# Conditioned state-space block on eight cores: gate columns, shift rows, W1's first piece and the carry, each put at another place

## Chip, cores and metric

The program runs on 8 cores of one Trainium2 chip (trn2), the same instructions on each core with other data. The metric is the device time in microseconds of the slowest core; lower is better. Engines are named as in the profile: PE is TensorE (PEld its weight loads), DVE is VectorE, ACT is ScalarE, POOL is GpSimd, SP is the engine whose queue issues most of the DMAs.

## The reference, cut to what matters

```python
mod = t @ Wm + bm                                   # [B, 6D]; t is the condition
shift_a, scale_a, gate_a, shift_ff, scale_ff, gate_ff = split(mod, 6)
y_mod = ln(y) * (1 + scale_a) + shift_a
...
Bu = einsum('bld,pd->blp', y_mod, B_bar)            # complex, 128 states
xs = associative_scan((Lam_bar, Bu), axis=1)        # x_l = Lam_bar * x_(l-1) + Bu_l
a_y = 2 * einsum('blp,dp->bld', xs, C).real + D_diag * y_mod
y = y + gate_a * a_y
scale_c, shift_c = split(t @ Wc + bc, 2)
y_norm = ln(y) * (1 + scale_c) + shift_c
h = gelu((y_norm * (1 + scale_ff) + shift_ff) @ W1 + b1)
out = y + gate_ff * (h @ W2 + b2)
```

Four sequences of 1024 tokens, D = 512, 128 complex states, hidden width 2048, all float32.

## The kernel before

**Tiling.** Each sequence is split over two cores, 512 tokens each, and a core works in two halves of 256 tokens (`HALVES`, `HTOK`). The order of every engine is written out by hand: five blocks (`sync`, `gpsimd`, `tensor`, `scalar`, `vector`), each a straight list of instructions with semaphore waits between the engines. Nothing is scheduled, so an instruction that waits holds all that stands behind it on its engine.

**The recurrence.** The complex scan is done as a rotation, a real scan and a rotation back. `own_b_product(h, c)` on PE makes the real (c = 0) and imaginary (c = 1) products of half h. On DVE `rotate_real(h)` and `rotate_imag(h)` multiply them by tables of cosines and sines, `rotate_sum(h)` adds, `recur(h)` scans, `real_states(h)` and `minus_im_states(h)` rotate back into `z`. The C products on PE (line 683) take `z`. The second half's scan starts from state columns `st(10)`, `st(11)`, which `carry()` makes from the last column of the first half's scan: four DVE instructions on tensors 128x1, and only `recur(1)` reads them. What the tokens before this core's contribute comes from the prefix products (`pre_b_products`, line 556) and sums on DVE.

**Modulation columns.** `t @ Wm` for one part is four matmuls of 32 rows (`mod_rows`, line 576: S1 is the shift, GA the gate), a copy of the rows by ACT, four transposes (`turn_rows`, line 600) and a short sum on DVE (`strip_sums`, line 1086). From the gate's columns come `dcol` and the semaphore `skip_ready`; ACT scales C by them (`c_nat`) and then makes the skip input (`skip_input`, written to `pre_u`), for the skip products on PE (line 678). The four parts for the feed-forward input (`FF_MODS`: F1, A2, S2, SF) are one group of matmuls on PE (`ff_modulations`, line 610), which waits until all four have been loaded. After it come a copy by ACT, a transposition (line 618), the transposition of the normalized tokens (`turn_y`, line 690), three short DVE instructions on `mcol` and `par`, and then the feed-forward input `u2`, `u_hi`, `u_lo` on DVE and ACT (`ff_input`, the rows `u<-bank,par`).

**Feed-forward.** Each float32 product is made of three: high and low parts of both operands. ACT copies the high part of a weight piece (`w1_hi`, line 804), and the low part is a subtraction of two SBUF tensors: `split_w1(f)` on POOL (line 440), `split_w2(f)` on DVE (line 974, rows `w_lo<-w_raw,w_hi`). The loop runs over steps; step s has the W1 products of input f (lines 725, 726, 734) and the W2 products of step s - 2 (lines 540 to 542). In each step ACT makes GELU and `h_hi`, and DVE makes `h_lo`. PE's W1 products of step s begin with

```python
                if step >= LAG:
                    pe.wait_ge(h_lo_done, step - LAG + 1)
```

with LAG = 2, so step 3 waits for the `h_lo` of steps 0 and 1. The second half's recurrence runs between the steps on DVE: `rotate_real(1)` in step 0, behind that step's `h_lo` and `split_w2`, `rotate_imag(1)` in step 1, and so on. POOL begins the splits f = 2 to 5 when all four `u_lo` of the first half are done (`u2_lo_done`), and makes one more in each step.

**Loads.** SP issues them in one list; near its middle stand the FF modulations' weights of 1024 KB each, with the first 128 columns of W1's first group (256 KB, `w1_first_loaded`) ahead of the last of them (SF), and the group's other columns (768 KB, `w1_loaded[0]`) behind it.

In the profile each float32 matmul shows as two instructions.

Of the kernel before, what the change touches and what calls it, by code (L numbers as in the profile page):

```python
# [23 lines left out]
P = 128  # L24
# [3 lines left out]
TOK = LEN // PER_SEQ  # L28
# [5 lines left out]
KD = D // P  # L34
# [68 lines left out]
def build(nc, gate_row, x_in, prefix_in, cond_in, cond_row_in, small_in, mod_in, rows_in, b_in, c_in, w1_in, w2_in, out):  # L103
    with ExitStack() as ctx:
# [244 lines left out]
        @block.sync  # L349
        def _(sp):  # L350
            def load_mod(c):
                sp.dma_start(mod_w[:, c], mod_in[c]).then_inc(mod_loaded[c], 16)

            def load_w1(g):
                sp.dma_start(w1_raw[g][:], w1_in[g]).then_inc(w1_loaded[g], 16)

            def load_w2(g):
                part = slice(g * GROUP, (g + 1) * GROUP)
                sp.dma_start(w2_raw[:, part], w2_in[:, part]).then_inc(w2_loaded[g], 16)

            sp.dma_start(small[:], small_in).then_inc(small_loaded, 16)
            for i in range(TILES):
                sp.dma_start(prefix[:, i], prefix_in[i]).then_inc(prefix_loaded[i], 16)
            sp.dma_start(cond[:], cond_in).then_inc(cond_loaded, 16)
            load_mod(A1)
            sp.dma_start(b_raw[:], b_in).then_inc(b_loaded, 16)
            for i in range(TILES):
                sp.dma_start(x[:, i], x_in[i]).then_inc(x_loaded[i], 16)
            load_mod(S1)
            load_mod(GA)  # L370
            sp.dma_start(c_nat[:], c_in).then_inc(c_loaded, 16)
            for c in FF_MODS[:-1]:
                load_mod(c)
            sp.dma_start(w1_raw[0][:, :, 0:P], w1_in[0, :, :, 0:P]).then_inc(w1_first_loaded, 16)
            load_mod(FF_MODS[-1])
            sp.dma_start(w1_raw[0][:, :, P:TOK], w1_in[0, :, :, P:TOK]).then_inc(w1_loaded[0], 16)

            sp.wait_ge(a1_rows_done, 2)
            load_w2(0)
            load_w1(1)  # L380
            sp.wait_ge(s1_rows_done, 1)
            load_w2(1)
            load_w1(2)
            sp.wait_ge(gate_rows_done, 1)
            load_w2(2)
            sp.dma_start(cond_row[:], cond_row_in).then_inc(cond_row_loaded, 16)
            sp.wait_ge(b_done, 2 * HALVES)
            sp.dma_start(b_raw[:].rearrange("p k c s -> p (k c s)"), mod_in[GF, :, 0:2 * D]).then_inc(ff_gate_loaded[0], 16)


            sp.wait_ge(prefix_summed, 1)
            sp.wait_ge(out_table_ready, 1)
            sp.wait_ge(rotated_in, HALVES)
            load_w1(3)
            sp.wait_ge(ff_rows_done, 1)
            load_w2(3)

            sp.dma_start(row_b2[:], rows_in).then_inc(b2_loaded, 16)
            sp.wait_ge(c_done, TILES)
            sp.dma_start(c_gated[:].rearrange("p c d -> p (c d)"), mod_in[GF, :, 2 * D:4 * D])\  # L400
                .then_inc(ff_gate_loaded[1], 16)
            sp.wait_ge(ff_col_ready, 1)
            sp.dma_start(gate_row, params(GF)).then_inc(ff_col_stored, 16)
            sp.wait_ge(ff_col_stored, 16)
            sp.dma_start(ff_row[:], gate_row.rearrange("p k -> (p k)").unsqueeze(0).to_broadcast([P, D]))\
                .then_inc(ff_row_ready, 16)
            for n, (i, cols) in enumerate(PIECES):
                if n not in STORED_BY_ACT:
                    sp.wait_ge(y_out[n], 1)
                    sp.dma_start(out[i, :, cols], x[:, i, cols]).then_inc(y_stored[n], 16)  # L410
            for n in range(len(PIECES)):
                sp.wait_ge(y_stored[n], 16)

        @block.gpsimd
        def _(pool):
# [95 lines left out]
                    .then_inc(w1_split, count)  # L511

            pool.wait_ge(minus_im_ready, 1)
            split_w1(0)
            pool.wait_ge(y_normed, HTILES)
            for f in range(1, W1_BEFORE_INPUT):
                split_w1(f)
            pool.wait_ge(u2_lo_done, KD)
            for f in range(W1_BEFORE_INPUT, GROUP):
# [18 lines left out]
        def _(pe):  # L538
# [13 lines left out]
            def pre_b_products(k):  # L552

                for c in range(2):
                    pe.wait_ge(pre_u_ready, max(k, c) + 1)
                    last = nc.tensor.matmul(bank[PRE_B[c]][:], b_raw[:, k, c], pre_u[:, k],
                                            start=(k == 0), stop=(k == KD - 1))
                    if k == KD - 1:
                        last.then_inc(pre_b_done, 1)
# [75 lines left out]
                nc.tensor.transpose(pre_bank(k)[:, tile(1)], prefix[:, 1, tile(k)], unit).then_inc(pre_last_turned, 1)  # L635
            a1_turn(1)
            pe.wait_ge(b_loaded, 16)
            for k in range(KD - 1):
                pre_b_products(k)
            pe.wait_ge(pre_u_ready, KD)  # L640
            mod_rows(S1, S1_BANKS[0], s1_rows_done)
            pre_b_products(KD - 1)
            pe.wait_ge(a1_ready, 2)
            pe.wait_ge(s1_rows_copied, 1)
            turn_rows(S1_BANKS[1], s1_cols_turned)
# [148 lines left out]
        def _(act):  # L794
# [94 lines left out]

            def split_w1(f, count=1):  # L890
                g, part = f // GROUP, slice(f % GROUP * P, (f % GROUP + count) * P)
                act.wait_ge(w1_first_loaded if f < 1 else w1_loaded[g], 16)
                copy(w1_hi[g][:, :, part], w1_raw[g][:, :, part]).then_inc(w1_hi_done, count)

            def skip_input(h):
# [62 lines left out]
        def _(dve):  # L958
# [208 lines left out]
            for part in range(2):  # L1167
# [4 lines left out]
                if part == 0:  # L1172
# [1 line left out]
                    side(stt(out_c[:], cos[:], GAIN_RE, part_c[:], ALU.mult, ALU.subtract))  # L1174
                    dve.wait_ge(gain_scaled, 2)
                    stt(out_s[:], sin[:], GAIN_RE, part_s[:], ALU.mult, ALU.add).then_inc(out_table_ready, 1)
            dve.wait_ge(gate_cols_turned, 1)
            strip_sums(GA, GATE_BANKS[1])
            then(add(dcol[:, 0:KD], mods(GA), bias(GA)))
            mul(dcol[:, KD:2 * KD], dcol[:, 0:KD], d_col).then_inc(skip_ready, 1)  # L1180
            side(sub(st(8), st(0), st(3)))
            stt(st(9), st(2), -1.0, st(1), ALU.mult, ALU.subtract).then_inc(prefix_summed, 1)
            dve.wait_ge(prefix_summed, 1)
# [13 lines left out]
            def rotate_imag(h):  # L1197

                part = half(h)
                dve.wait_ge(b_done, 2 * h + 2)  # L1200
                side(mul(z[:, 2, part], own_b(h, 1), sin[:]))
                side(mul(z[:, 3, part], own_b(h, 1), cos[:]))
                if h == 0:
                    dve.wait_ge(dve_step, steps[0] - 2)
                    side(stt(st(8), shift_b(1), MINUS_SUM_S, st(8), ALU.mult, ALU.add))
                    side(stt(st(9), shift_b(1), MINUS_SUM_C, st(9), ALU.mult, ALU.add))

# [41 lines left out]
                sub(z[:, 3, part], z[:, 3, part], part_s[:]).then_inc(minus_im_ready, 1)  # L1249

            rotate_real(0)
            rotate_imag(0)
            rotate_sum(0)
            recur(0)
            dve.wait_ge(out_table_ready, 1)
            real_states(0)
            minus_im_states(0)
            carry()

            def second(h):  # L1260
                return slice(2 * TILES + h * HTILES, 2 * TILES + (h + 1) * HTILES)
# [74 lines left out]
            for step in range(STEPS):  # L1336
                dve.wait_ge(h_hi_done, step + 1)
                low(h_low(step), hidden(step), h_high(step)).then_inc(h_lo_done, 1)
                if step + W2_AHEAD < FT:
                    split_w2(step + W2_AHEAD)  # L1340

                if step == STATES_SECOND_AT:
                    rotate_real(1)
                if step == STATES_SECOND_AT + 1:
                    rotate_imag(1)
                if step == STATES_SECOND_AT + 2:
                    rotate_sum(1)
                if step == STATES_SECOND_AT + 3:
                    recur(1)
                if step == STATES_SECOND_AT + 4:  # L1350
                    real_states(1)
                if step == STATES_SECOND_AT + 5:
                    minus_im_states(1)
                if step == NORM_SECOND_AT:
                    for i in range(HTILES, TILES):
                        residual(i)
                if step == NORM_SECOND_AT + 1:
                    second_moments(1)
                    rsqrt(second(1), 0, 5)
                if step == NORM_SECOND_AT + 2:  # L1360
                    rsqrt(second(1), 5)
                    second_normalize(1)
                if step == INPUT_SECOND_AT:
                    ff_input(1)
                if step == INPUT_SECOND_AT + 1:
                    ff_input_lo(1)
                if step == FF_MOD_AT:
                    dve.wait_ge(cond_row_loaded, 16)
                if FF_MOD_AT <= step < FF_MOD_AT + KD:
                    ff_gate(step - FF_MOD_AT)  # L1370
                if step == FF_MOD_AT + KD:
                    dve.wait_ge(mod_dve, 1)
                    add(params(GF), mods(GF), bias(GF)).then_inc(ff_col_ready, 1)

                if GATES_AT <= step < GATES_AT + HTILES:
                    n = step - GATES_AT
                    dve.wait_ge(ff_row_ready, 16)
                    dve.wait_ge(y_biased, HALVES)
                    gate(n)
                    add_residual(n)  # L1380
# [61 lines left out]
```

## Time and profile before

| what | value |
|---|---|
| time, median of 3 runs (lowest to highest) | 150.02 us (149.75 to 150.03) |
| the profiled execution's own time | 150.57 us |
| its span, slowest core (all cores) | 148.8 us (147.0 to 148.8) |
| PE busy | 137.4 us, 92% of the span, 824 instructions |
| DVE busy | 94.0 us, 63%, 265 instructions |
| ACT busy | 70.9 us, 48%, 154 instructions |
| POOL busy | 42.8 us, 29%, 74 instructions |

The span runs from the first to the last instruction of a core; the time of an execution holds some 1.8 us more. "Busy" counts an instruction from its start to its end on the engine, also where it stands still in between.

### The profile page before, as it was taken

Reading aid. Unit: us, or ns where it says so; the run is one execution under the profiler, and the core shown is the slowest. Engines: PE = TensorE matmul, PEld = TensorE weight load, DVE = VectorE, ACT = ScalarE, POOL = GpSimd, SP = SyncE. Lnnn points to the kernel's source line nnn. Section 1 sums busy time; section 2 is a strip of 40 time slices with the busy share of each in tenths; the row PEclk is TensorE's granted clock in tenths of the full one; section 3 lists DMA queues with packets and bytes.
Section 4 is the critical chain, followed back from the end, with each engine's and each line's share of the span. In section 5 each row is a group of like instructions: output and inputs, shape, how many; then the busy total and the mean of one; then the engine's idle time right before and its main releaser. Section 6 shows DMA issues by size and latency. Waiting matters only on the chain.

```text
span 148.8 us, 2324 instructions; the slowest of 8 cores (147.0 to 148.8 us)
## 1 busy us (share of the span) xinstructions
PE 137.4 (92%) x824; PEld 111.0 (75%) x824; DVE 94.0 (63%) x265; ACT 70.9 (48%) x154; POOL 42.8 (29%) x74
## 2 busy tenths in 40 slices
PE   2997889999997999999999999999999999999980
PEld 2985424688325989883998998888899899899850
DVE  1978988969998799999799478242231111451162
ACT  3296618788315887743375595432133232232300
POOL 2370683200303496453036430000000079000021
PEclk9999999999999999999999999999999999999999
DMA  7799999999999997894500000000001700021004
GB/s 124 222 273 280 349 366 356 325 302 308 365 339 322 346 322 188 228 282 127 119 22 0 4 0 0 0 0 4 0 0 4 62 10 0 0 82 62 0 0 141
DMA packets 6539, 22.07 MB, mean 148 GB/s; under 512 B 768, under 2 KB 2560, under 8 KB 4736
## 3 DMA queue, kind: packets, MB, share of 16 engines
q1 hardware_dynamic: 6384, 21.80, 48.7%
q8 instruction: 6, 0.10, 0.3%
q10 hardware_dynamic: 144, 0.13, 0.3%
q14 instruction: 5, 0.04, 0.1%
HBM read 20.87 MB, written 1.05 MB: 147 GB/s over the span
## 4 chain that ended last, share of the span: by engine, by line
PE 59%; DVE 14%; ACT 2%; issue 1%; ACTq 0%
PE bank L725 9%; PE bank L726 9%; PE bank L734 9%; PE bank L540 8%; PE bank L541 8%; PE bank L542 8%; DVE z L974 4%; PE bank L683 4%; DVE w_lo L974 3%; PE bank L610 2%; DVE z L1222 2%; DVE x L974 2%; DVE h_lo L974 1%; DVE par L974 1%; PE bank L690 1%
## 5 line engine op out<-in xcount | busy, mean ns | idle before, releaser
L974 DVE TENSOR_TENSOR h_lo<-bank,h_hi 128x256 fp32r<-128x256 f32 (+1 forms) x29 | 12.8, 440 | 40.8 <-ACT h_hi L804 40.8
L440 POOL TENSOR_TENSOR w_lo<-w_raw,w_hi 128x512 fp32r<-128x512 f32 x16 | 21.9, 1380 | 39.5 <-ACT w_hi L804 30.4
L725 PE MATMUL bank<-u_hi,w_hi 128*128 128x256 f32 (+1 forms) x120 | 31.8, 295 | 0.8 <-ACT u_hi L810 0.7
L726 PE MATMUL bank<-u_hi,w_lo 128*128 128x256 f32 (+1 forms) x120 | 31.1, 290 | 0.0
L804 ACT ACTIVATE h_hi<-bank 128x256 fp32r<-128x256 f32 (+1 forms) x29 | 11.6, 399 | 29.3 <-PE bank L542 29.2
L725 PEld LDWEIGHTS bank<-u_hi,w_hi 128*128 128x128 f32 x120 | 22.8, 190 | 3.0 <-issue 1.3
L540 PE MATMUL bank<-w_hi,h_hi 128*128 128x512 f32 x62 | 24.5, 394 | 0.0
L541 PE MATMUL bank<-w_lo,h_hi 128*128 128x512 f32 x62 | 24.4, 394 | 0.0
L542 PE MATMUL bank<-w_hi,h_lo 128*128 128x512 f32 x62 | 24.1, 389 | 0.0
L726 PEld LDWEIGHTS bank<-u_hi,w_lo 128*128 128x128 f32 x120 | 22.9, 191 | 1.4 <-issue 0.2
L938 ACT ACTIVATE bank<-bank,small 128x256 f32<-128x256 f32 (+1 forms) x30 | 13.9, 463 | 20.8 <-PE bank L734 20.8
L804 ACT ACTIVATE w_hi<-w_raw 128x512 fp32r<-128x512 f32 x32 | 18.6, 625 | 4.5 <-DMA w_raw<-h_w 4.5
L734 PE MATMUL bank<-u_lo,w_hi 128*128 128x256 f32 (+1 forms) x120 | 20.0, 290 | 0.0
L734 PEld LDWEIGHTS bank<-u_lo,w_hi 128*128 128x128 f32 x120 | 16.9, 192 | 0.3
L974 DVE TENSOR_TENSOR w_lo<-w_raw,w_hi 128x512 fp32r<-128x512 f32 x16 | 15.1, 946 | 0.5
L542 PEld LDWEIGHTS bank<-w_hi,h_lo 128*128 128x128 f32 x62 | 11.7, 188 | 2.6
L540 PEld LDWEIGHTS bank<-w_hi,h_hi 128*128 128x128 f32 x62 | 11.7, 189 | 1.7
L541 PEld LDWEIGHTS bank<-w_lo,h_hi 128*128 128x128 f32 x62 | 11.7, 189 | 1.5
L623 PE MATMUL bank<-small 128*128 128x128 f32 x56 | 7.9, 314 | 2.9 <-DMA small<-h_small 2.9
L434 POOL TENSOR_TENSOR row_b<-ff_row,row_b 128x512 f32<-128x512 f32 x1 | 1.3, 1288 | 31.4 <-DMA ff_row<-ff_gate_row 31.4
L623 PEld LDWEIGHTS bank<-small 128*128 128x128 f32 x56 | 7.7, 166 | 2.9 <-DMA small<-h_small 2.9
L683 PE MATMUL bank<-c_gated,z 128*128 128x512 f32 x16 | 7.7, 610 | 0.4 <-DVE z L974 0.3
(171 smaller groups left out, 185.0 us busy)
## 6 DMA issues: line engine op xcount, KB each, us to landing
mod_w<-h_mod SPq DMA_DIRECT2D x7, 1024.0 KB, 20.0
w_raw<-h_w SPq DMA_DIRECT2D x7, 1024.0 KB, 19.5
prefix<-h_prefix SPq DMA_DIRECT2D x4, 256.0 KB, 4.5
x<-h_x SPq DMA_DIRECT2D x4, 256.0 KB, 11.9
w_raw<-h_w SPq DMA_DIRECT2D x1, 768.0 KB, 20.9
b_raw<-h_b SPq DMA_DIRECT2D x1, 512.0 KB, 10.6
c_nat<-h_c SPq DMA_DIRECT2D x1, 512.0 KB, 17.5
b_raw<-h_mod SPq DMA_DIRECT2D x1, 512.0 KB, 12.7
```

Source lines behind the costliest of these rows:

```text
L440: return nc.gpsimd.tensor_tensor(o, a, b, ALU.subtract)
L540: nc.tensor.matmul(dst, w_hi, v_hi, start=first, stop=False)
L541: nc.tensor.matmul(dst, w_hi, v_lo, start=False, stop=False)
L542: return nc.tensor.matmul(dst, w_lo, v_hi, start=False, stop=last)
L623: nc.tensor.transpose(bank[A1_BANKS[0][1]][:, tile(n % KD)], unit, unit)
L683: last = nc.tensor.matmul(tile_bank(i)[:], z[:, 2 + c, tile(i)], c_gated[:, c], start=False, stop=(c == 1))
L725: nc.tensor.matmul(hidden(step), w1_hi[g][:, k, part], u_hi[:, k, tokens(step)], start=(j == 0), stop=False)
L726: nc.tensor.matmul(hidden(step), w1_lo[g][:, k, part], u_hi[:, k, tokens(step)], start=False, stop=False)
L734: last = nc.tensor.matmul(hidden(step), w1_hi[g][:, k, part], u_lo[:, k, tokens(step)], start=False, stop=(j == KD - 1))
L804: return nc.scalar.activation(o, a, ACT.Copy)
L938: nc.scalar.activation(hidden(step), hidden(step), ACT.Gelu_apprx_tanh, bias=small[:, SM_B1 + f:SM_B1 + f + 1]).then_inc(gelu_done, 1)
L974: return nc.vector.tensor_tensor(o, a, b, op)
```

## The change

Five edits. (1) On PE the four matmuls for the shift's rows stand one prefix product later: behind seven of the eight, where they stood behind six. (2) On DVE the sum of the gate's columns, with `dcol` and `skip_ready`, stands behind `rotate_real(0)`; a `settle()` in `rotate_imag(0)` takes the place of a wait that counted instructions. (3) The first piece of W1's first group holds 256 columns (512 KB) and the rest 256 (512 KB); ACT's splits of f = 0 and f = 1 both wait for the first piece. (4) POOL makes the splits of f = 0 and f = 1 one behind the other; f = 1 no longer waits for `y_normed`. (5) `carry()` stands behind `rotate_real(1)` in step 0 of the feed-forward loop, and no more behind `minus_im_states(0)`.

```diff
@@ sync
-            sp.dma_start(w1_raw[0][:, :, 0:P], w1_in[0, :, :, 0:P]).then_inc(w1_first_loaded, 16)
+            first = slice(0, W1_BEFORE_INPUT * P)
+            sp.dma_start(w1_raw[0][:, :, first], w1_in[0, :, :, first]).then_inc(w1_first_loaded, 16)
             load_mod(FF_MODS[-1])
-            sp.dma_start(w1_raw[0][:, :, P:TOK], w1_in[0, :, :, P:TOK]).then_inc(w1_loaded[0], 16)
+            rest = slice(W1_BEFORE_INPUT * P, TOK)
+            sp.dma_start(w1_raw[0][:, :, rest], w1_in[0, :, :, rest]).then_inc(w1_loaded[0], 16)
@@ gpsimd
             pool.wait_ge(minus_im_ready, 1)
-            split_w1(0)
-            pool.wait_ge(y_normed, HTILES)
-            for f in range(1, W1_BEFORE_INPUT):
+            for f in range(W1_BEFORE_INPUT):
                 split_w1(f)
@@ tensor, pre_b_products
                 for c in range(2):
+                    if (k, c) == (KD - 1, 1):
+                        pe.wait_ge(pre_u_ready, KD)
+                        mod_rows(S1, S1_BANKS[0], s1_rows_done)
                     pe.wait_ge(pre_u_ready, max(k, c) + 1)
@@ tensor
-            for k in range(KD - 1):
+            for k in range(KD):
                 pre_b_products(k)
-            pe.wait_ge(pre_u_ready, KD)
-            mod_rows(S1, S1_BANKS[0], s1_rows_done)
-            pre_b_products(KD - 1)
@@ scalar, split_w1
-                act.wait_ge(w1_first_loaded if f < 1 else w1_loaded[g], 16)
+                act.wait_ge(w1_first_loaded if f < W1_BEFORE_INPUT else w1_loaded[g], 16)
@@ vector
-            dve.wait_ge(gate_cols_turned, 1)
-            strip_sums(GA, GATE_BANKS[1])
-            then(add(dcol[:, 0:KD], mods(GA), bias(GA)))
-            mul(dcol[:, KD:2 * KD], dcol[:, 0:KD], d_col).then_inc(skip_ready, 1)
+            settle()
             side(sub(st(8), st(0), st(3)))
@@ vector, rotate_imag
-                    dve.wait_ge(dve_step, steps[0] - 2)
+                    settle()
@@ vector
             rotate_real(0)
+            dve.wait_ge(gate_cols_turned, 1)
+            strip_sums(GA, GATE_BANKS[1])
+            then(add(dcol[:, 0:KD], mods(GA), bias(GA)))
+            mul(dcol[:, KD:2 * KD], dcol[:, 0:KD], d_col).then_inc(skip_ready, 1)
             rotate_imag(0)
...
             minus_im_states(0)
-            carry()
@@ vector, the loop over steps
                 if step == STATES_SECOND_AT:
                     rotate_real(1)
+                    carry()
```

`carry()`, which is moved as it is:

```python
                side(mul(st(6), z1, sin[:, last_of]))
                then(mul(st(7), z0, sin[:, last_of]))
                side(stt(st(10), z0, cos[:, last_of], st(6), ALU.mult, ALU.add))
                side(stt(st(11), z1, cos[:, last_of], st(7), ALU.mult, ALU.subtract))
```

DVE in steps 0 and 1 of the feed-forward loop, as it stands now after the change: `h_lo` and `w_lo` of step 0, the two instructions of `rotate_real(1)`, then the next step.

```order
L974 TENSOR_TENSOR h_lo<-bank,h_hi 128x256
L974 TENSOR_TENSOR w_lo<-w_raw,w_hi 128x512
L974 TENSOR_TENSOR z<-bank,cos 128x256
L974 TENSOR_TENSOR z<-bank,sin 128x256
L974 TENSOR_TENSOR state<-z,sin 128x1 x2
L986 SCALAR_TENSOR_TENSOR state<-z,cos,state 128x1 x2
L974 TENSOR_TENSOR h_lo<-bank,h_hi 128x256
L974 TENSOR_TENSOR w_lo<-w_raw,w_hi 128x512
```

The two `state` rows are the carry; it stands between `rotate_real(1)` and the `h_lo` of step 1, which before followed `rotate_real(1)` directly.

DVE around the first half's rotation, as a difference (`mcol` and `dcol` are the gate's columns, `state` the state columns, `z<-bank` the rotations):

```order
 L986 SCALAR_TENSOR_TENSOR z,state<-bank,pre_s 128x512
-L1086 TENSOR_REDUCE mcol<-bank 128x4
-L974 TENSOR_TENSOR dcol<-mcol,small 128x4
-L974 TENSOR_TENSOR dcol<-dcol,small 128x4
 L974 TENSOR_TENSOR state<-state 128x1
 L986 SCALAR_TENSOR_TENSOR state<-state 128x1
...
 L974 TENSOR_TENSOR z<-bank,sin 128x256
 L986 SCALAR_TENSOR_TENSOR state<-bank,col,state 128x1 x2
+L1086 TENSOR_REDUCE mcol<-bank 128x4
+L974 TENSOR_TENSOR dcol<-mcol,small 128x4
+L974 TENSOR_TENSOR dcol<-dcol,small 128x4
 L974 TENSOR_TENSOR z<-bank,sin 128x256
```

The three instructions on the gate's columns have moved from ahead of the first rotation to behind its real part.

PE at the prefix products after the change (`pre_u` is the prefix input; the rows `bank<-mod_w,cond 32x512` are the shift's; before, the counts of the rows `bank<-pre_u,b_raw` around them were 6 and 2):

```order
L638 MATMUL bank<-small,prefix 128x128 x4
L597 MATMUL bank<-small,ff_rows 128x128 x2
L559 MATMUL bank<-pre_u,b_raw 128x512 x7
L579 MATMUL bank<-mod_w,cond 32x512 x4
L559 MATMUL bank<-pre_u,b_raw 128x512
L603 MATMUL bank<-small,ff_rows 128x128 x4
```

One product of two has moved ahead of the shift's rows.

## Rows read from the trace of the kernel before

**Rows 1.** Spans and mean granted TensorE clock of two cores.

```profile
core 1: 148.8 us, clock 1.000
core 5: 148.4 us, clock 0.994
```

**Rows 2.** Core 1, 48.4 to 68.6 and 68.6 to 143 together: us, busy us by engine.

```profile
sum 94.60, PE 94.44 PEld 82.94 DVE 51.44 ACT 42.98 POOL 25.45; mean PE 47.22 PEld 41.47 DVE 25.72 ACT 21.49 POOL 12.73
```

**Rows 3.** Timeline of PE, core 1, 37 to 48.4: start, us, instructions.

```profile
37.50 3.88 PE L683 MATMUL bank<-c_gated,z 128*128 128x512 f32 x8 [0.33 <-DVE z L974]
41.31 3.64 PE L610 MATMUL bank<-mod_w,cond 128*32 128x512 f32 x32
...
48.32 0.36 PE L725 MATMUL bank<-u_hi,w_hi 128*128 128x256 f32 x1 [0.69 <-ACT u_hi L810]
```

**Rows 4.** Timeline of DVE, core 1, 46 to 48.

```profile
46.58 0.73 DVE L974 TENSOR_TENSOR par<-mcol 128x4 f32<-128x4 f32 x1
...
47.62 0.54 DVE L989 TENSOR_SCALAR u<-bank,par 128x256 f32<-128x256 f32 x1
```

**Rows 5.** Timelines of PE and DVE, core 6, same place.

```profile
40.21 3.64 PE L610 MATMUL bank<-mod_w,cond 128*32 128x512 f32 x32 [0.29 <-DMA mod_w<-h_mod]
...
46.19 0.54 DVE L989 TENSOR_SCALAR u<-bank,par 128x256 f32<-128x256 f32 x1
```

**Rows 6.** SP's issues of W1's first piece, SF and W1's rest, core 1.

```profile
12.00 0.62 SPq L374 DMA_DIRECT2D w_raw<-h_w  x1
12.66 9.28 SPq L352 DMA_DIRECT2D mod_w<-h_mod  x1
21.98 1.06 SPq L376 DMA_DIRECT2D w_raw<-h_w  x1
```

**Rows 7.** The same three, KB and us from issue to landing.

```profile
w_raw<-h_w SPq DMA_DIRECT2D x1, 256.0 KB, 25.1
mod_w<-h_mod SPq DMA_DIRECT2D x1, 1024.0 KB, 28.1
w_raw<-h_w SPq DMA_DIRECT2D x1, 768.0 KB, 20.9
```

**Rows 8.** PE at the shift's rows: core 1, then core 5.

```profile
22.56 1.06 PE L576 MATMUL bank<-mod_w,cond 128*32 128x512 f32 x8 [0.97 <-DMA mod_w<-h_mod]
...
22.57 1.06 PE L576 MATMUL bank<-mod_w,cond 128*32 128x512 f32 x8
```

**Rows 9.** DVE and, last, PE at the first rotation, core 1.

```profile
31.13 0.17 DVE L1086 TENSOR_REDUCE mcol<-bank 128x4 f32<-128x16 f32 x1 [1.42 <-PE bank L600]
...
31.87 0.42 DVE L974 TENSOR_TENSOR z<-bank,cos 128x256 f32<-128x256 f32 x1
...
32.86 0.42 DVE L974 TENSOR_TENSOR z<-bank,sin 128x256 f32<-128x256 f32 x1
...
32.23 0.60 PE L566 MATMUL bank<-u,b_raw 128*128 128x257 f32 x2
```

**Rows 10.** DVE and POOL at the carry's place of before, core 1.

```profile
38.40 0.22 DVE L974 TENSOR_TENSOR state<-z,sin 128x1 f32<-128x1 f32 x2
...
38.66 1.43 DVE L986 SCALAR_TENSOR_TENSOR state<-z,cos,state 128x1 f32<-128x1 f32 x2
38.80 1.27 POOL L440 TENSOR_TENSOR w_lo<-w_raw,w_hi 128x512 fp32r<-128x512 f32 x1 [11.70 <-ACT w_hi L804]
```

**Rows 11.** DVE in steps 0 and 1, core 1.

```profile
54.48 0.41 DVE L974 TENSOR_TENSOR h_lo<-bank,h_hi 128x256 fp32r<-128x256 f32 x1
54.82 0.79 DVE L974 TENSOR_TENSOR w_lo<-w_raw,w_hi 128x512 fp32r<-128x512 f32 x1
```

**Rows 12.** POOL's splits f = 4, then f = 4 and 5 in one row; core 1.

```profile
53.29 1.76 POOL L440 TENSOR_TENSOR w_lo<-w_raw,w_hi 128x512 fp32r<-128x512 f32 x1
...
53.29 3.47 POOL L440 TENSOR_TENSOR w_lo<-w_raw,w_hi 128x512 fp32r<-128x512 f32 x2
```

**Rows 13.** PE, core 1, first W1 product of step 3.

```profile
55.45 0.28 PE L725 MATMUL bank<-u_hi,w_hi 128*128 128x256 f32 x1
```

## The prediction

> **What bounds the kernel now.** I read the spans first: core 1 is the slowest at 148.8, core 5 follows 0.4 behind [rows 1]. Then PE's busy time by stretches: from 48.4 to 143 PE is busy 94.44 of 94.60 us [rows 2], at a granted clock of 1.000 over the span, the 2.4 GHz level [rows 1]. So once the feed-forward loop has begun, at 48.32 [rows 3], everything PE loses or gains reaches the end, one for one, and there is no slack on PE to hide a new wait. The change can therefore act in two ways: through the moment at which the loop starts, and through waits that it puts into the loop.
>
> What sets the loop's start is a line of steps. PE runs the C products from 37.50, then at once the FF modulations at 41.31 (call this moment T) [rows 3]; these need the SF weights, which landed at 12.66 + 28.1 = 40.8 [rows 6, 7]. After T come the copy, the transpositions and the three short instructions on `par`, and DVE begins the feed-forward input at 47.62 [rows 4], so T + 6.31. The last stretch holds a stall: the first `par` took 0.73 [rows 4], and on core 6, where the same one was less disturbed, the input began at 46.19 with T = 40.21, so T + 5.98 [rows 5].
>
> **The start of the loop.** *Shift's rows (edit 1).* On core 1 PE stood 0.97 idle for the shift's weights; on core 5 it did not stand at all [rows 8]. A prefix product put ahead of the wait fills it, so on core 1 all that follows on PE comes up to 0.97 earlier, and on core 5 nothing does: there the rows start later and the last product follows them, with the same total.
>
> *Rotations (edit 2).* DVE stood 1.42 for the gate's columns, and `rotate_real(0)` began at 31.87 behind their sum [rows 9]. It will now begin about when its product is done. But `rotate_imag(0)` began at 32.86, 0.03 after PE's product for it ended at 32.23 + 0.60 = 32.83 [rows 9]: this edit alone moves the real half and then waits for PE. Only what PE gains by edit 1 comes through, so the C products begin at most 0.97 earlier on core 1, at 36.5 or later, and end at 40.4 or later. The price of edit 2 is that the gate's sum comes later, by up to the 0.7 that the sum and its followers took ahead of the rotation (31.13 to 31.87) [rows 9]. Behind it wait ACT's scaling of C and the skip input, and for these PE's skip products. PE's idle time of 0.33 ahead of the C products [rows 3] covers that much; so on a core like 5, where PE gains nothing, I bound the price between nothing and 0.4 and take 0.2.
>
> *W1's first piece (edits 3 and 4).* SF's weights stand behind the first piece in SP's list, and the piece grows from 256 KB to 512 KB. W1's rest of 768 KB landed at 21.98 + 20.9 = 42.9, 2.1 after SF: 0.7 for 256 KB. SF's own 1024 KB landed 3.7 after the first piece (12.00 + 25.1 = 37.1), or 0.92 for 256 KB [rows 6, 7]. So SF lands between 0 (if longer rows of the piece cost nothing more) and 0.92 later; I take 0.7, from the piece that lands next: 41.5 on core 1, with T at 41.55. The C products are done by then, and what edits 1 and 2 gained on core 1 is a wait for a DMA. In return POOL's split of f = 1 no longer falls on the `par` instructions: the input comes at T + 5.98, not T + 6.31. That makes 47.53 against 47.62: 0.1 earlier. With the bounds of SF's landing T is 40.9 to 41.77, and the input 0.7 earlier to 0.15 later. On core 5, where SF is not what is waited for, 0.2 later and 0.33 earlier leave 0.1 earlier. Since the slowest core counts, the loop's start is worth -0.1, between -0.6 (core 5's lead of 0.4 and its own gain) and +0.15.
>
> **The carry in step 0 (edit 5).** Where it stood it cost nothing that counts. It was held from 38.66 until 40.09 (1.43 for two instructions on 128x1) by POOL's split of 38.80 [rows 10], but the second C product of the half ended only at 37.50 + 3.88 = 41.38 [rows 3], and the norm needs both. Taking it out gains nothing.
>
> Where it goes it meets POOL's splits, which stand back to back. After `rotate_real(1)` DVE is free at 54.48, where the `h_lo` of step 1 now starts [rows 11]. POOL's f = 4 runs from 53.29 to 55.05 and f = 5 ends at 53.29 + 3.47 = 56.76 [rows 12]. The carry reads two SBUF tensors, as `w_lo` does; `h_lo` and the rotations read PSUM and are not held. Step by step:
> - First carry instruction: due at 54.48, held until f = 4 lets go at about 55.0. Its partner goes with it or just misses; `then` waits for both.
> - POOL's f = 5 is due at 55.05 and takes the port as soon as it is free, in the gap that this wait leaves, at about 55.1. The row of before shows exactly that: the split of 38.80 came in between the carry's third and fourth instruction, and the fourth ended only when the split did [rows 10]. Alone a split lasts 1.27 [rows 10], so until 56.35.
> - The carry's last two instructions then need 0.1, and `h_lo` of step 1 runs from about 56.4 to 56.8 (0.41 [rows 11]).
> - PE's step 3 waits for this `h_lo`. It began at 55.45 [rows 13], 0.56 after the `h_lo` of before had ended at 54.89 [rows 11]. It now begins at 56.85: PE stands **1.4 us**.
>
> Queued behind the carry on DVE are that `h_lo`, `w_lo` and the whole second half of the scan; they come later by about the same 1.4 as PE, so they are not a second loss. ACT's later steps and POOL's splits follow PE. Bounds of the stall: 0 if POOL were not there (the carry's first pair took 0.26, 38.40 to 38.66 [rows 10], and with as much for the second that is 0.5 against 0.56 of slack), and 1.8 if f = 5 took the port ahead of the first carry instruction, which would put all four behind 56.35. I take 1.4, since at the same place the `w_lo` of 54.82 had ended at 55.61 [rows 11], so DVE, which had waited, went ahead of f = 5.
>
> The Trainium skill (SBUF — State Buffer, section "SBUF: two separate sides") says of this pair that whichever of a VectorE instruction with two SBUF inputs and a GpSimd instruction starts first gets the shared ports for the whole instruction, and the other blocks fully. The traces above agree as to who is held (1.43 and 0.73 held, `h_lo` at 0.41 not). Taken to the letter it has f = 4 until its end at 55.05 and f = 5 whole behind the first carry instruction, until about 56.45: a stall of 1.5, and a sum of 151.4 by the rule against 151.3 by the rows.
>
> **The sum.** -0.1 for the loop's start, +1.4 for the stall: the span goes from 148.8 to 150.1, the profiled execution from 150.57 (1.8 outside the span) to 151.9. The median of the runs shown, 150.02, is 0.55 below the profiled one, so the time is 151.3. A measurement of this kernel tells about 0.2% (0.3 us) from no change.
>
> **The rivals.**
> - *DVE keeps the port through the carry* (14 in 100). All four go at 55.0 and need 0.5, `h_lo` ends at 55.0 + 0.5 + 0.41 = 55.9, PE stands 0.45, and the time is 150.02 - 0.1 + 0.45 = 150.4. For it: DVE went ahead of f = 5 with its `w_lo`. Against: the split of 38.80 that came in between.
> - *POOL is out of the way* (12). If f = 5 comes only after the carry and f = 4 is over before 54.48, the carry's 0.5 stays within PE's slack of 0.56 and the loop's start decides: -0.1 to -0.6, in the middle 149.7, faster. For it: f = 1 is now split some five microseconds earlier. Against: f = 2 to 5 wait for `u2_lo_done`, which moves with the loop, so they stand where they stood relative to the carry. It decides at f = 4's end: 0.5 earlier or not.
> - *The change does nothing* (6). The carry is absorbed and SF's later landing eats the front's gain: 149.9 to 150.1.
> - My forecast has 68, with its own range of 150.8 to 151.8.
>
> Slower by over 0.2% is my forecast, nearly all of the first rival, less what bounds leave: 0.78; faster is most of the second: 0.11; the rest 0.11. The range from 149.8 to 151.9 leaves out the lower half of the second rival and a stall of 1.8 with a late SF.
>
> **What the profile after would show.** Right: PE idle ahead of the first product of step 3, 1.4 long, ended by DVE's `h_lo`; `state` rows of more than 1 us in step 0; PE not idle at the shift's rows, or hardly; FF modulations waiting for a DMA on core 1 or 0; `par` at 0.2. Wrong: no idle time of PE in steps 2 to 4 (then the port was free), FF modulations at 40.5 to 41 on every core (then the larger piece cost nothing), or `rotate_imag(0)` ahead of its product's old time on core 5. What would upset the whole: another core setting the time, or a POOL split that lasts otherwise than the rows show.

## The result

The time after is 151.26 us (median), before in the same comparison 149.95, so 1.31 more. The ratio is 1.0099, with a 95% interval of 1.0070 to 1.0128: slower. The prediction was 151.3. The profiled execution is slower than most: its own time is 152.16, with a span of 150.4 on core 4; in five others the slowest core had 149.2 to 149.5. One execution on either side (167.01 and 165.71) was in a slower state, after's with two cores at a granted clock of 0.83, and is left out of the ratio.

Spans and granted clock, as in [rows 1], of core 1 and of the slowest core now:

```profile
core 1: 149.6 us, clock 0.999
core 4: 150.4 us, clock 1.000
```

The clock is at 1.000, the 2.4 GHz level, as before, so it explains nothing. The next view is what PE waited for on core 4 from 30 us on (total, times, longest):

```profile
PE bank L613 <- DMA mod_w<-h_mod: 1.8, 1, 1.8
PE bank L725 <- DVE h_lo L974: 1.2, 1, 1.2
PE bank L725 <- ACT u_hi L810: 0.4, 1, 0.4
PE bank L678 <- ACT pre_u L807: 0.3, 1, 0.3
```

Two waits are large: one ahead of the loop (FF modulations), one within it (`h_lo`). The timeline of PE on core 4 places them; the rows answer to [rows 8], [rows 3] and [rows 13]:

```profile
22.24 1.06 PE L579 MATMUL bank<-mod_w,cond 128*32 128x512 f32 x8
...
34.52 1.09 PE L678 MATMUL bank<-small,pre_u 128*128 128x128 f32 x8 [0.27 <-ACT pre_u L807]
35.44 1.03 PE L569 MATMUL bank<-u,b_raw 128*128 128x256 f32 x4
36.45 3.88 PE L683 MATMUL bank<-c_gated,z 128*128 128x512 f32 x8
42.14 3.64 PE L613 MATMUL bank<-mod_w,cond 128*32 128x512 f32 x32 [1.81 <-DMA mod_w<-h_mod]
...
48.83 0.36 PE L725 MATMUL bank<-u_hi,w_hi 128*128 128x256 f32 x1 [0.37 <-ACT u_hi L810]
...
55.49 0.39 PE L541 MATMUL bank<-w_lo,h_hi 128*128 128x512 f32 x1
55.72 0.39 PE L542 MATMUL bank<-w_hi,h_lo 128*128 128x512 f32 x1
57.34 0.39 PE L725 MATMUL bank<-u_hi,w_hi 128*128 128x256 f32 x1 [1.23 <-DVE h_lo L974]
```

**The stall in step 3.** The bracket says 1.23, but that counts from the modelled end of the last product (55.72 + 0.39). Products follow each other every 0.23 (55.49, 55.72), so step 3 was due at 55.95, and it came 1.39 late. The safer reading is from the loop's start to step 3: before, 55.45 - 48.32 = 7.13 [rows 3, 13], now 57.34 - 48.83 = 8.51. On all eight cores it is 7.10 to 7.13 before and 8.50 or 8.51 after. So the stall is 1.37 to 1.40 on every core, 1.38 in the mean.

Why `h_lo` is late stands in the timeline of DVE on core 4 (the last row but one is the third carry instruction alone; the row above it is the third and fourth together), to be read against [rows 11]:

```profile
54.66 0.41 DVE L974 TENSOR_TENSOR z<-bank,sin 128x256 f32<-128x256 f32 x1
55.00 0.66 DVE L974 TENSOR_TENSOR state<-z,sin 128x1 f32<-128x1 f32 x2
55.69 1.26 DVE L986 SCALAR_TENSOR_TENSOR state<-z,cos,state 128x1 f32<-128x1 f32 x2
55.69 1.13 DVE L986 SCALAR_TENSOR_TENSOR state<-z,cos,state 128x1 f32<-128x1 f32 x1
56.87 0.41 DVE L974 TENSOR_TENSOR h_lo<-bank,h_hi 128x256 fp32r<-128x256 f32 x1
```

and in POOL's, core 4 (f = 3 and 4, then f = 3 to 5, as [rows 12]):

```profile
52.58 2.99 POOL L442 TENSOR_TENSOR w_lo<-w_raw,w_hi 128x512 fp32r<-128x512 f32 x2
52.58 4.22 POOL L442 TENSOR_TENSOR w_lo<-w_raw,w_hi 128x512 fp32r<-128x512 f32 x3
```

f = 4 ends at 52.58 + 2.99 = 55.57. The first pair of the carry, due at 55.00, ends at 55.66, so it was held until then. f = 5 ends at 56.80. The third carry instruction, on 128x1, lasts 1.13 and ends at 56.82. Then come the fourth and `h_lo`.

**The start of the loop.** On core 4 it is 0.51 later than on core 1 before, since PE stood 1.81 for SF. That isn't so on every core. Core 1, timeline of PE:

```profile
37.15 3.88 PE L683 MATMUL bank<-c_gated,z 128*128 128x512 f32 x8
40.96 3.64 PE L613 MATMUL bank<-mod_w,cond 128*32 128x512 f32 x32
...
47.65 0.35 PE L725 MATMUL bank<-u_hi,w_hi 128*128 128x256 f32 x1 [0.37 <-ACT u_hi L810]
```

Here SF isn't waited for, and the loop begins 0.67 earlier than in [rows 3]. Over the eight cores the loop began at 46.89 to 48.32 before (mean 47.60) and at 46.95 to 48.83 after (mean 47.58). What sets cores 1 and 4 of after apart is mostly SF's landing. SP's issue of SF and its KB and us to landing, core 4 of after, then core 1 of after:

```profile
12.81 7.24 SPq L352 DMA_DIRECT2D mod_w<-h_mod  x1
...
mod_w<-h_mod SPq DMA_DIRECT2D x1, 1024.0 KB, 29.2
w_raw<-h_w SPq DMA_DIRECT2D x1, 512.0 KB, 26.5
```

```profile
12.73 7.13 SPq L352 DMA_DIRECT2D mod_w<-h_mod  x1
...
mod_w<-h_mod SPq DMA_DIRECT2D x1, 1024.0 KB, 26.7
w_raw<-h_w SPq DMA_DIRECT2D x1, 512.0 KB, 23.9
```

Issued within 0.1 of each other, SF landed at 42.0 and 39.4.

**Adding up.** In the profiled executions: +0.51 for the start, +1.38 for the stall, +0.07 from step 3 to the last product (57.34 to 145.97, before 55.45 to 144.01), -0.36 behind it (4.4 to the span's end, before 4.8): 1.6, the difference of the spans. In the medians: 1.31; with the 1.38 of the trace taken for the stall, that leaves -0.07 for all else.

### The profile page after: what moved, and what is told of

The parts are those of the page before. It is cut to its first block, busy times and chain, and to the rows that moved or that the text cites. A ratio compares the mean times of both kernels' runs of the same rounds, so it can differ in the third digit from the quotient of the medians.

```text
span 150.4 us, 2323 instructions; the slowest of 8 cores (148.5 to 150.4 us)
## 1 busy us (share of the span) xinstructions
PE 138.6 (92%) x824; PEld 111.8 (74%) x824; DVE 92.7 (62%) x265; ACT 70.6 (47%) x154; POOL 43.1 (29%) x74
## 3 DMA queue, kind: packets, MB, share of 16 engines
HBM read 20.87 MB, written 1.05 MB: 146 GB/s over the span
## 4 chain that ended last, share of the span: by engine, by line
PE 57%; DMA 19%; DVE 10%; SPq 7%; ACT 2%; issue 2%; ACTq 0%
DMA mod_w<-h_mod 19%; PE bank L725 9%; PE bank L726 9%; PE bank L734 9%; PE bank L540 8%; PE bank L541 8%; PE bank L542 8%; DVE w_lo L974 3%; SPq L352 3%; PE bank L613 2%; DVE x L974 2%; SPq L368 2%; DVE z L1219 2%; DVE z L974 1%; PE bank L683 1%
## 5 line engine op out<-in xcount | busy, mean ns | idle before, releaser
L974 DVE TENSOR_TENSOR h_lo<-bank,h_hi 128x256 fp32r<-128x256 f32 (+1 forms) x29 | 12.8, 440 | 41.5 <-ACT h_hi L804 41.5
L626 PE MATMUL bank<-small 128*128 128x128 f32 x56 | 8.8, 335 | 3.1 <-DMA small<-h_small 3.1
L626 PEld LDWEIGHTS bank<-small 128*128 128x128 f32 x56 | 8.5, 179 | 3.1 <-DMA small<-h_small 3.1
L559 PE MATMUL bank<-pre_u,b_raw 128*128 128x512 f32 x16 | 7.4, 604 | 0.7 <-ACT pre_u L807 0.7
```

The lines of the kernel that those rows point to most:

```text
L626: nc.tensor.transpose(bank[A1_BANKS[0][1]][:, tile(n % KD)], unit, unit)
L974: return nc.vector.tensor_tensor(o, a, b, op)
```

## The experiments

**Theory 1:** the loss is the carry in step 0, held by POOL's splits. **Theory 2** (from the 1.81 on core 4): the loss is SF's later landing behind the larger piece. Both waits show in the trace of after, so the runs take them apart.

The three chips of these runs granted PE a clock of 0.81, between its two levels, in long stretches, where the chip of the result kept 1.00; so each kernel is compared with the kernel before on the same chip, run beside it. Where no interval is given, there is none. On the first and third of these chips the stretches are long on cores 0 to 3, which set the time, and short on cores 4 to 7; for either group I give the largest span, as a median over the runs.

### First chip: one part at a time

Before: 154.41 us, cores 0 to 3 152.6, cores 4 to 7 150.5.

**e1_carry_back**, the change without edit 5:

```diff
             minus_im_states(0)
+            carry()
...
                     rotate_real(1)
-                    carry()
```

> The kernel after with the carry put back behind the first half's last rotation (edit 5 undone, the other four kept). Theory 1, the carry is held by POOL's splits in step 0 and PE stands 1.2 us in step 3: that idle time is gone, and the time falls from 151.26 by 1.2 to about 150.0, no different from the kernel before. Theory 2, the time is lost because SF's weights land later and the feed-forward modulations wait for them (1.8 us on the profiled core): the time stays at 151.0 to 151.3.

154.32 us; cores 0 to 3 152.5, cores 4 to 7 150.55. Of PE's waits from 48 us on, core 4 shows one:

```profile
PE bank L725 <- ACT u_hi L810: 0.3, 1, 0.3
```

The wait for `h_lo` is gone, and with it the loss, with the larger piece still in place. So theory 2 isn't needed for the loss on this chip. But on this chip no core of e1 waits for SF: it landed at 39.5 to 40.6, and the FF modulations begin only at 41.5 to 42.3. What that wait is worth at a full clock has to be read from the result's own trace: there the loop begins 0.02 earlier in the mean of the cores, against 1.38 for the stall.

**e2_carry_only**, the kernel before with edit 5 alone:

```diff
             minus_im_states(0)
-            carry()
...
                     rotate_real(1)
+                    carry()
```

> The kernel before with the carry moved to step 0 (edit 5 alone). Theory 1: PE stands 1.2 to 1.4 us ahead of the first product of step 3, and the time is 149.95 + 1.25 = 151.2. Theory 2: no change, 149.9 to 150.1, since nothing is loaded otherwise.

155.12 us (+0.71); cores 0 to 3 153.35, cores 4 to 7 151.5 (+1.0). PE, core 4:

```profile
57.25 0.38 PE L725 MATMUL bank<-u_hi,w_hi 128*128 128x256 f32 x1 [1.12 <-DVE h_lo L974]
```

One edit of five brings the stall and the loss.

**e3_piece_back**, the change without edits 3 and 4 (the piece of 128 columns, and POOL's f = 1 behind `y_normed`):

```diff
-            first = slice(0, W1_BEFORE_INPUT * P)
+            first = slice(0, P)
...
-            for f in range(W1_BEFORE_INPUT):
+            split_w1(0)
+            pool.wait_ge(y_normed, HTILES)
+            for f in range(1, W1_BEFORE_INPUT):
```

> The kernel after with W1's first piece of 128 columns again and POOL's split of f = 1 behind the normalized tokens again (edits 3 and 4 undone; shift's rows, gate's columns and carry as after). Theory 1: PE's idle time in step 3 stays at 1.2; SF lands about 0.7 earlier, so the loop starts up to 0.5 earlier than in the kernel before and the time is 150.7 to 151.1. Theory 2: the whole loss goes, 149.4 to 149.9.

155.36 us (+0.95); 153.55 and 151.55 (+0.95, +1.05). With SF's landing as before, the loss stays.

**e4_split_late**, edits 1 and 2, the carry at its old place, the small piece, and POOL's f = 1 behind the `par` instructions (a signal from DVE, `ff_par_ready`), a try for a better version:

```diff
-            for f in range(W1_BEFORE_INPUT):
+            split_w1(0)
+            pool.wait_ge(ff_par_ready, 1)
+            for f in range(1, W1_BEFORE_INPUT):
```

> Edits 1 and 2 kept, the carry back behind the first half's last rotation, W1's first piece of 128 columns, and POOL's split of f = 1 made to wait until the feed-forward parameters are done, so that it can hold none of the three short instructions that make them. If both the carry's place and SF's landing cost what the two theories say, the loop starts 0.5 to 0.7 us earlier than in the kernel before, PE has no idle time in step 3, and the time is 149.3 to 149.5. If the loop's start is bound otherwise (the gate's columns later, the skip input), 149.8 to 150.1.

154.37 us; 152.55 and 150.3 (-0.05, -0.2). `par` is no longer held (timeline of DVE, core 4, against 0.73 in [rows 4]):

```profile
47.43 0.16 DVE L976 TENSOR_TENSOR par<-mcol 128x4 f32<-128x4 f32 x1
```

but nothing of it shows in the time: the gain that was expected didn't come.

### Second chip: is it POOL?

This chip granted 0.835 on average on every core; the time before is 166.00.

**e5_pool_waits**, the change, with POOL's splits from f = 4 on held back until the `h_lo` of step 1 is done:

```diff
+            pool.wait_ge(h_lo_done, 2)
             for f in range(W1_AHEAD, FT):
```

> The kernel after, with one wait more: POOL begins the split of f = 4 only when DVE has made the h_lo of step 1, which stands behind the carry. The carry stays in step 0 with the same instructions, but no split of f = 4 or 5 can run beside it. Theory 1, POOL holds the carry: the carry's four instructions take 0.5 us in all, PE's idle time in step 3 falls from 1.2 to 0.3 or less, and against the kernel before the ratio falls from 1.0099 to 1.000 to 1.003. Rival, the carry costs by its own length and place on DVE, whoever else runs: PE still stands about 1 us and the ratio stays at 1.007 to 1.010.

166.01 us, ratio 1.0003 (0.9991 to 1.0015): no loss, with the carry still in step 0. That would be evidence only if the change itself loses on this chip, which wasn't run here; on the third chip both were run.

**e7_carry_back_again** and **e8_split_late_again**, e1 and e4 unchanged:

> The kernel after with the carry put back behind the first half's last rotation, once more, beside the two above on one chip. Theory 1: ratio 0.997 to 1.002 and no idle time in step 3. Theory 2, the later landing of SF: 1.007 or more.

> Edits 1 and 2, the carry back, W1's first piece of 128 columns and POOL's split of f = 1 behind the feed-forward parameters, once more. Where the granted clock stays at full speed ahead of the loop, the loop starts 0.4 to 0.7 earlier than before, ratio 0.995 to 0.998; where the clock falls there, PE is late and hides it: 0.998 to 1.001.

165.97 (ratio 0.9997, 0.9983 to 1.0011) and 166.01 (1.0001, 0.9991 to 1.0010). Neither differs from before: on this chip what edits 1 to 4 do to the loop's start isn't to be seen.

### Third chip: control, another place, POOL again

Before: 154.30 us, cores 0 to 3 152.5, cores 4 to 7 150.5.

**e9_after_again**, the change itself:

> The kernel after as it is, as the control beside the runs of this call. At a granted clock of 1.00 in the loop PE stands 1.2 us in step 3 and the ratio is 1.007 to 1.012. If the chip grants 0.81 in the loop, theory 1 has the same carry held for the same time against longer steps of PE: 0.3 to 0.7 of idle time, ratio 1.002 to 1.006.

155.24 us (+0.94); 153.45 (+0.95) and 151.7 (+1.2). Timeline of DVE, core 4:

```profile
54.37 0.66 DVE L974 TENSOR_TENSOR state<-z,sin 128x1 f32<-128x1 f32 x2
55.07 1.26 DVE L986 SCALAR_TENSOR_TENSOR state<-z,cos,state 128x1 f32<-128x1 f32 x2
56.25 0.41 DVE L974 TENSOR_TENSOR h_lo<-bank,h_hi 128x256 fp32r<-128x256 f32 x1
```

and of PE, core 4 and core 1:

```profile
56.72 0.39 PE L725 MATMUL bank<-u_hi,w_hi 128*128 128x256 f32 x1 [1.14 <-DVE h_lo L974]
```

```profile
58.08 0.42 PE L725 MATMUL bank<-u_hi,w_hi 128*128 128x256 f32 x1 [0.74 <-DVE h_lo L974]
```

The carry's durations on core 4 are those of the result, to the hundredth.

**e10_carry_step1**, the change with the carry one step later:

```diff
                     rotate_real(1)
-                    carry()
                 if step == STATES_SECOND_AT + 1:
                     rotate_imag(1)
+                    carry()
```

> The kernel after with the carry one step later, behind the second half's imaginary rotation in step 1. POOL's f = 5 ends there soon after DVE comes to the carry, and PE needs the h_lo behind it some 1.7 us after it came in the kernel before. Theory 1: the carry may be held 0.5, but no idle time of PE in steps 2 to 5, ratio 0.997 to 1.002. Rival, DVE is full and any work put into the loop comes out late: PE stands 0.5 or more ahead of a step or of the second half's C products, ratio 1.003 to 1.007.

154.32 us, ratio 1.0031 (0.9939 to 1.0122); 152.5 and 150.5, both as before. DVE, core 4:

```profile
56.50 0.66 DVE L974 TENSOR_TENSOR state<-z,sin 128x1 f32<-128x1 f32 x2
57.19 0.35 DVE L986 SCALAR_TENSOR_TENSOR state<-z,cos,state 128x1 f32<-128x1 f32 x2
57.46 0.42 DVE L974 TENSOR_TENSOR h_lo<-bank,h_hi 128x256 fp32r<-128x256 f32 x1
```

POOL, core 4 (f = 3 to 5, then f = 6):

```profile
52.37 4.70 POOL L442 TENSOR_TENSOR w_lo<-w_raw,w_hi 128x512 fp32r<-128x512 f32 x3
57.59 1.29 POOL L442 TENSOR_TENSOR w_lo<-w_raw,w_hi 128x512 fp32r<-128x512 f32 x1 [0.53 <-ACT w_hi L804]
```

The first pair is held here too, until f = 5 ends at 57.07. But POOL then waits for ACT, so the second pair takes 0.35 and not 1.26, and PE waits in no step. The same four instructions, one step later, cost nothing that shows. The place one step further on (e6_carry_step2, behind `rotate_sum(1)`) gave no result: W1's last group is loaded over the sines, which the carry would still read there.

**e11_pool_waits_again**, e5 unchanged:

> The kernel after with POOL's split of f = 4 made to wait for the h_lo of step 1, beside its control. Theory 1: the four instructions of the carry take 0.6 in all, PE's idle time in step 3 is 0 to 0.3, and the ratio is lower than the control's by what PE's idle time was (0.008 at a clock of 1.00, 0.003 at 0.81). Rival, the carry costs by its own place: the ratio of the control.

154.43 us, ratio 1.0001 (0.9977 to 1.0026); 152.65 (+0.15) and 151.1 (+0.6). DVE, core 4:

```profile
54.69 0.21 DVE L975 TENSOR_TENSOR state<-z,sin 128x1 f32<-128x1 f32 x2
54.94 0.35 DVE L987 SCALAR_TENSOR_TENSOR state<-z,cos,state 128x1 f32<-128x1 f32 x2
```

POOL, core 4 (f = 2 and 3, then f = 4 and on):

```profile
50.65 2.91 POOL L442 TENSOR_TENSOR w_lo<-w_raw,w_hi 128x512 fp32r<-128x512 f32 x2 [9.19 <-DVE u_lo L975]
55.70 6.25 POOL L442 TENSOR_TENSOR w_lo<-w_raw,w_hi 128x512 fp32r<-128x512 f32 x4 [2.15 <-DVE h_lo L975]
```

PE, core 4 (step 3, then the second half's C products):

```profile
55.70 0.36 PE L726 MATMUL bank<-u_hi,w_hi 128*128 128x256 f32 x1
...
70.63 1.98 PE L684 MATMUL bank<-c_gated,z 128*128 128x512 f32 x4 [1.03 <-DVE z L975]
```

POOL stands still from 53.56 to 55.70. With no split running, the carry takes 55.29 - 54.69 = 0.6 and PE doesn't wait in step 3, on the chip on which e9 loses 0.94. That shows the collision with POOL to be the cause, not the carry's own length. The splits held back fall on DVE later: on cores 4 to 7 the second half's C products wait, some 1.2 in all. Those cores don't set the time on this chip. At a full clock on all cores this version would lose again; that is argued from cores 4 to 7, not shown.

**e12_split_late_third**, e4 unchanged:

> Edits 1 and 2, the carry back, W1's first piece of 128 columns, POOL's split of f = 1 behind the feed-forward parameters. At a granted clock of 1.00 ahead of the loop: ratio 0.995 to 0.998, the loop starts 0.4 to 0.7 earlier. At 0.81 there: 0.998 to 1.001.

154.12 us, ratio 0.9965 (0.9917 to 1.0013); 152.3 and 150.5. That it beats before isn't shown, nor at a full clock excluded.

## Why the prediction came out at the time

- **The stall (edit 5): right in mechanism and size.** Predicted 1.4, measured 1.37 to 1.40 on the eight cores. The first pair was held until f = 4 ended, f = 5 came in between the pairs, and the second pair stood behind it, as forecast. e1, e2 and e10 tie the loss to the carry's place, e11 to POOL. The 0.5 reckoned for a carry that nobody holds is 0.6 in e11.
- **The rivals.** "DVE keeps the port" falls with the third instruction's 1.13; "POOL is out of the way" with f = 4's end at 55.57, 6.74 after the loop's start, where it was 6.73 before (55.05 - 48.32); "nothing" with the ratio.
- **The old place gains nothing: held.** e1, with the carry there, is 0.09 below the kernel before on its chip; e10, with the carry elsewhere, is 0.02 above it on its own. Neither differs by more than the scatter.
- **Edits 1 and 2: the mechanism held, the gain isn't shown.** PE had a wait at the shift's rows on cores 0 to 3 before (0.41 to 0.97) and has none on any core now. On core 1 the rotations now start at 30.34 and 32.39 (31.87 and 32.86 in [rows 9]), the second after 0.56 of waiting for PE's product, and the C products come 0.35 earlier, within the bound of 0.97. But one core's difference can't be put down to the edits: on cores 5, 6 and 7, where PE stood for nothing there in either trace, the C products came 1.17 earlier, 0.67 later and 0.65 later. The price is better fixed: PE now stands 0.27 to 0.39 ahead of the skip products and no longer 0.33 ahead of the C products, and from the gate's transposes (`turn_rows`) to the C products it takes 7.12 to 7.14 on all cores, where it took 7.00 or 7.01. That is 0.12, within 0 to 0.4 and below the 0.2 taken.
- **A sign of being wrong that came.** On core 5 `rotate_imag(0)` began at 31.57, well ahead of the 32.87 of before. It still waited 0.55 for PE's product. PE was 1.31 early there by the first transposes behind the prefix products (24.08, before 25.39), without a wait at the shift's rows in either trace, so edit 1 hasn't brought it. What has brought it isn't shown. Another core than core 1 set the profiled time, too, which the prediction had named as what would upset it.
- **`par` and the input: held.** The input of core 4 begins at T + 5.99. From T to the loop's start it takes 6.68 to 6.70 on all eight cores, where it took 7.01 on seven of them (6.68 on core 6). The rows are, of DVE on core 4,

```profile
47.40 0.16 DVE L974 TENSOR_TENSOR par<-mcol 128x4 f32<-128x4 f32 x1
...
48.13 1.00 DVE L989 TENSOR_SCALAR u<-bank,par 128x256 f32<-128x256 f32 x2 [0.29 <-PE bank L690]
```

- **The step that failed: "SF lands at 41.5 on core 1, with T at 41.55".** It landed at 39.4 there, and T was 40.96. The waits for SF were expected on cores 1 and 0; they came on cores 4, 2, 5 and 3 (1.81, 1.03, 0.41, 0.16) and not on 0 and 1; on core 5, put down as a core on which SF is not waited for, it was. The average term was right: over all profiles SF landed at 39.63 with the small piece (48 cores) and at 40.32 with the large one (56), 0.69 later, for a forecast of 0.7 (0.35 to 0.86 within the single groups of runs). But the standard deviation between cores and executions is 0.6, and I added 0.7 to core 1's one landing as though that core would draw it again. The loop's start, forecast at -0.1, was -0.02 in the mean of the cores and +0.51 on the core that set the profiled time, outside the bounds of -0.6 to +0.15. The lower bound, too, rests on a slip: it takes core 5 as the next behind core 1, but core 0, at 148.6, was only 0.2 behind. In the mean of the cores the C products come 0.15 earlier, the waits for SF cost some 0.4 more, and the way from T to the loop's start is 0.28 shorter. That the median came out within 0.04 is owed to the stall being the same on all cores, and, by luck, to the front averaging out.

The Trainium skill (SBUF — State Buffer, section "SBUF: two separate sides") has the engine that starts first keep the shared ports for its whole instruction while the other blocks. The trace agrees: 1.13 for 128x1 beside a split, and 0.35 for the pair with none (e10, e11). The estimate worked to the letter from it was a stall of 1.5; the rows gave 1.4, nearer to the 1.38.

## What to carry to other kernels

Price a moved instruction by what runs beside it at the new place on an engine that the traces show holding it, not by its own length: four instructions on 128x1 cost 1.38 here, and nothing that shows one step later. Look above all for a dependence within the moved piece, since in its gap the other engine's next long instruction can get in (here f = 5, between the two pairs), and for what stands behind it in the same queue. And where a start hangs on a DMA, take its landing over all cores, with its spread, not from the slowest core's one row.

## What the runs showed of the hardware

- A stall's bracket can understate it: 1.23 shown, 1.38 lost, because the last product's end is modelled 0.16 after the next could have begun.
- The same DMA, issued at the same place in the list, landed between 38.6 and 41.0 (small piece) or 39.3 and 42.0 (large piece) over cores and executions.
- The granted clock differed between chips for the same program: core 1 of the change had 0.999 over the span in the result and 0.944 in e9. Core 1 in e9, by windows (busy us by engine, then the clock, DMA share and GB/s):

```profile
22.00:37.00 15.00, 15.00 (x78) 10.44 (x77) 11.89 (x44) 11.52 (x25) 2.63 (x13) 0.84 0.99 322
83.00:150.00 67.00, 66.19 (x396) 58.61 (x394) 25.26 (x59) 24.08 (x54) 11.96 (x9) 1.00 0.06 13
```

  PE was busy all through either stretch, and got 0.84 in one and 1.00, the 2.4 GHz level, in the other. Where the clock is lower the same collision costs less: PE reaches step 3 later by itself (7.77 after the loop's start on core 1 of e10, 7.13 to 7.23 on cores 4 to 7), while with the carry in step 0 PE starts that step at nearly the same point of the loop (8.67 and 8.52 in e9), so 0.9 is lost and not 1.3 to 1.4.
